# Node run of a graph network: the residual addition done by TensorE into the bank, and a copy by ScalarE

### What does this kernel compute?

```python
h = relu(layernorm(x)); y = layernorm(h) * ln_gamma + ln_beta       # layer 0
o = y @ cheb_w[0] - y @ cheb_w[2] + cheb_b                          # no messages
h = leaky(o, 0.01)                                                  # then gat_w, mean of heads
x1 = x + leaky(mean_of_heads(h @ gat_w) + gat_b, 0.01)
h = relu(layernorm(x1))                                             # layer 1, no messages
x2 = x1 + layernorm(h) * gamma + beta
```

### What does the change do?

The VectorE stage that adds x1 to bank 5 is taken away. TensorE opens bank 5 with a product of x1 and the identity, and the row of beta is added to it in place of opening the bank. ScalarE gets a stage of lag 5 at tick 4 that waits for the residual and for the store of the buffer's last content, and copies bank 5 to x2.

```diff
-def rows_by(nc, out, paired, weights, beta, W):
+def rows_by(nc, out, paired, weights, beta, W, first=True):
-    nc.tensor.matmul(out, W.ones_row[:], beta.rearrange("a s c -> a (s c)"), start=True, stop=False)
+    nc.tensor.matmul(out, W.ones_row[:], beta.rearrange("a s c -> a (s c)"), start=first, stop=False)
...
@@ vector @@
-                def c(i, r, g):
-                    yield 12
-                    dve.wait_ge(m["residual"], g + 1)
-                    nc.vector.tensor_tensor(x2[:, r], x1[:, r], as_rows(bank(5)), ALU.add).then_inc(m["x2_done"], 1)
-                ring_loop(dve, NODE_GROUPS, [a], [], [h], [b], [scale_b], [c])
+                ring_loop(dve, NODE_GROUPS, [a], [], [h], [b], [scale_b])
@@ tensor @@
                     hold(pe, m["x2_done"], g)
-                    rows_by(nc, bank(5), ybf[:], W.cm1, W.beta_rows[:, 1], W).then_inc(m["residual"], 1)
+                    nc.tensor.matmul(bank(5), W.ident[:], x1[:, r].rearrange("p s c -> p (s c)"), start=True, stop=False)
+                    rows_by(nc, bank(5), ybf[:], W.cm1, W.beta_rows[:, 1], W, False).then_inc(m["residual"], 1)
@@ scalar @@
-                ring_loop(act, NODE_GROUPS, [columns, a], [tabs, base], [mean], [b], [residual], lead=COLUMN_PARTS)
+                def result(i, r, g):
+                    yield 4
+                    act.wait_ge(stored[r], i * 32 + 32)
+                    act.wait_ge(m["residual"], g + 1)
+                    nc.scalar.activation(x2[:, r], as_rows(bank(5)), ACT.Copy).then_inc(m["x2_done"], 1)
+                ring_loop(act, NODE_GROUPS, [columns, a], [tabs, base], [mean], [b], [residual], [result], lead=COLUMN_PARTS)
```

### What did one profiled run look like?

The page is one execution under the profiler, slowest core; times in us unless marked ns, Lnnn a source line. Parts: engine busy times, 40 slices in busy tenths (PEclk is TensorE's granted clock), DMA queues, the critical chain, the costliest instruction groups (busy, mean ns, idle before and its releaser), DMA issues. The chain is left out here.

```text
span 7153.5 us, 72284 instructions
## 1 busy us (share of the span) xinstructions
PE 4200.9 (59%) x15414; PEld 1940.9 (27%) x15414; DVE 4291.1 (60%) x6878; ACT 2413.7 (34%) x5349; POOL 3760.4 (53%) x3646
## 2 busy tenths in 40 slices
PE   7887776666555547775555388588844434553000
PEld 3333444444322222221111244233311111121000
DVE  6665998778555544442000899599944446786443
ACT  0001766555322211111222377233311115564221
POOL 7773014544455556564655234466546545664666
PEclk9988998888676665555665688788865557776555
DMA  4322554444333322222332233233323332222221
GB/s 59 56 39 41 123 130 135 136 132 135 91 80 73 78 56 50 50 49 65 74 77 71 72 113 116 57 81 80 78 81 104 102 93 52 61 64 56 59 66 48
DMA packets 531259, 569.33 MB, mean 80 GB/s; under 512 B 296530, under 2 KB 311000, under 8 KB 529545
## 3 DMA queue, kind: packets, MB, share of 16 engines
q1 hardware_dynamic: 310522, 434.91, 20.9%
q0 software_dynamic: 116816, 104.86, 7.9%
q10 hardware_dynamic: 103840, 28.71, 3.2%
HBM read 328.73 MB, written 303.31 MB: 88 GB/s over the span
## 5 line engine op out<-in xcount | busy, mean ns | idle before, releaser
L1034 POOL DMA_INDIRECT l_got<-d_x,l_near x1176 | 1162.4, 988 | 868.6 <-issue 459.6
L1042 POOL DMA_INDIRECT ln_xd<-d_xt,idsE x392 | 393.7, 1004 | 823.1 <-PE ps L348 390.6
L729 PE MATMUL ps<-hot_lo,hot_w 128*128 128x512 bf16 x2352 | 563.0, 397 | 90.8 <-issue 87.5
L1034 POOL DMA_INDIRECT p_got<-d_ext,p_near x392 | 378.9, 967 | 325.1 <-DMA p_near<-in_src_rows 207.6
L1034 POOL DMA_INDIRECT p_got<-d_sums,p_near x392 | 398.7, 1017 | 275.7 <-issue 228.2
L615 POOL DMA_INDIRECT d_pos<-place,near x392 | 445.4, 1136 | 180.1 <-issue 117.2
L1034 POOL DMA_INDIRECT p_got<-d_h,p_near x392 | 377.5, 963 | 284.3 <-DMA p_near<-d_ls 159.5
L2274 POOL DMA_INDIRECT out<-fi_res,fi_near x392 | 381.7, 974 | 247.4 <-issue 176.8
L1208 DVE TENSOR_TENSOR_SCAN p_sums<-same,p_sums,ps 65x1024 f32<-65x1024 f32 (+1 forms) x98 | 229.6, 2343 | 449.3 <-remote 224.4
L1706 POOL TENSOR_TENSOR at_own<-at_hd,at_al 128x1024 f32<-128x1024 f32 x49 | 188.9, 3856 | 374.0 <-ACT at_al L1800 317.6
L1465 DVE SCALAR_TENSOR_TENSOR et_hid<-et_hid 128x512 f32<-128x512 f32 x49 | 34.1, 695 | 581.1 <-ACT et_hid L1489 362.6
(11 more groups left out here) (375 smaller groups left out, 10997.8 us busy)
## 6 DMA issues: line engine op xcount, KB each, us to landing
d_x<-ln_x SPq DMA_DIRECT2D x196, 256.0 KB
l_xd<-d_x SPq DMA_DIRECT2D x147, 256.0 KB
d_ext<-ln_ext SPq DMA_DIRECT2D x98, 264.0 KB
d_xt<-in_x_wide ACTq DMA_DIRECT2D x49, 520.0 KB
ln_x<-in_x SPq DMA_DIRECT2D x98, 256.0 KB
d_h<-ln_hb SPq DMA_DIRECT2D x98, 256.0 KB
d_x<-l_x SPq DMA_DIRECT2D x98, 256.0 KB
out<-d_x SPq DMA_DIRECT2D x49, 512.0 KB
```

The costliest lines, as they stand in the source:

```text
L729: last = nc.tensor.matmul(bank(h), hot_w[:, r, k], hot_lo[:, r, 512 * h:512 * h + 512], start=False, stop=False)
L1034: nc.gpsimd.indirect_dma_start(out=out[:, q], out_offset=None, in_=source, in_offset=bass.IndirectOffsetOnAxis(ap=ids[:, q:q + 1], axis=0) ...
L1042: nc.gpsimd.indirect_dma_start(out=out[:, q], out_offset=None, in_=source, in_offset=bass.IndirectOffsetOnAxis(ap=ids[:, g, q:q + 1], axis=0),
```

### How fast was the old version?

| what | value |
|---|---|
| time, median of 3 runs | 7146.33 us (7135.52 to 7147.61) |
| the profiled execution's own time | 7155.42 us |
| its span | 7153.5 us |
| node run, first to last addition of x1 and residual | 736.5 to 1897.9 us |
| 740 to 1880 us: TensorE matmul busy | 795.67 us of 1140 |
| the same: VectorE busy | 943.89 us |
| the same: ScalarE busy | 703.05 us |
| the same: GpSimd busy | 422.35 us |
| the same: granted TensorE clock, share of full | 0.87 |
| the same: DMA engines' busy share | 0.46 |

### What was expected?

It took the loop from one h to the next, through TensorE's products and ScalarE, to set the turn: 16.7 us, 4.4 us more, 430 us in 98 turns, plus 50 us for a lower clock, giving 7630 us (7470 to 7850).

### What happened to the run time?

The kernel now needs 5.0% more time.

| | kernel before | changed kernel |
|---|---|---|
| time, median | 7140.09 us (10 runs) | 7497.15 us (9 runs) |
| ratio to before, 95% interval | | 1.0500 (1.0475 to 1.0524) |
| finished h of one group to the next, mean over the node run | 12.01 us | 15.57 us |
| granted TensorE clock, 900 to 1700 us | 0.87 | 0.87 |
| VectorE idle before the second norm's reciprocal, 900 to 1700 us | 7.9 us in 65 turns | 284.2 us in 51 turns |

The turn is taken from the first and last start of VectorE's operation that makes h: before 702.8 to 1867.8 us, after 673.0 to 2183.3 us, each divided by 97. The difference, 3.56 us, times 98 turns is 349 us; the medians differ by 357 us. Behind the last start of h the two traces are alike, 5285.7 and 5286.4 us. So the loss lies in the node run.

A forecast was written before the change was run, and what follows sets the result against it.

The forecast's parts named there:

- direction: Whole kernel: slower, chance 0.94; within 0.2% 0.02; faster by over 0.2% 0.04.
- mechanism: Node run: the loop from h through TensorE's products and ScalarE sets the turn; the change makes it 4.4 us longer.
- the place of the wait: ScalarE's new copy waits for the residual ahead of the second norm's root; VectorE's reciprocal moves from 3.2 to 10.0 us after h.
- From the end of h to the copy: Changed turn, first stretch: about 6.2 us of products up to the residual, 1.5 us more for the identity.
- Copy, two parts of the mean and root: ScalarE's stretch before VectorE's second-norm reciprocal: 0.6 us copy, 1.4 us for the two parts, 0.3 us root.
- A lower clock: Node run: TensorE idle for a larger share, its granted clock of 0.87 may fall; 0.5 us a turn, 50 us.
- From the second norm's reciprocal to the root of the first, and on to the next h: End of the turn: VectorE needs 1.7 us to the first norm's variance, then 5.0 us from its root to next h.
- The identity product as a cost of its own: TensorE, between h and the residual: two passes of 742 ns, 1.5 us a turn.
- VectorE's share: VectorE's addition runs beside ScalarE's copy and root, so removing it shortens the loop hardly at all.
- The other side of the forecast: Node run: slack between turns hides ScalarE's wait, VectorE keeps its 1.74 us a turn, 6975 us; faster had chance 0.04.

### Why was the prediction right, and where its terms were off?

**The main cause.** ScalarE's new copy stands at tick 4 of its turn (ticks give the order in which an engine issues the work of one turn) and waits for the residual. TensorE computes the residual behind the product of the mean, and that product waits for h. Behind the copy in ScalarE's fixed order stand the two parts of the mean and the root of the second norm, and VectorE can't go on without that root: its idle time before the reciprocal is 284.2 us between 900 and 1700 us, where it was 7.9 us. With that one copy moved from tick 4 to tick 8, behind the root, the kernel's ratio to the one before fell from 1.0500 to 1.0065; with the copy kept at tick 4 and the identity product left out it stayed at 1.0487. The Trainium skill states the rule in "PSUM — Partial Sum Buffer", section "Engine vs sequencer instructions": the queues of ScalarE, VectorE and GpSimd are strict FIFO. The trace agrees: ScalarE was idle for 327.2 us before 51 copies, and the part of the mean that stands behind each copy followed it with 0.0 us idle.

**What was forecast.** The prediction was 7630 us, some 480 us on the 7146 us of the first three runs, within 7470 to 7850 us; measured were 7497.15 us, 357 us more than before, near the lower end. Its direction, its mechanism and the place of the wait held. Its size was a third too large. It had added up one turn of the changed kernel, from the end of one h to the end of the next: 16.7 us, and 0.5 us for a lower clock, 17.2 us in all. Between 900 and 1700 us the traced turn is 15.8 us in the mean (12.4 us in the kernel before), and its stretches, also in the mean, are these:

- *From the end of h to the copy, forecast 7.7 us* (6.2 us of products and 1.5 us for the identity). Measured 7.1 us, 8.1 and 6.7 us in two turns in succession. The term that was too large is the 1.5 us. In the kernel before, VectorE's addition, which waited for the same residual, started 6.5 us after h, so the product made the stretch only 0.6 us longer; by the events of the residual's semaphore it was 6.3 us before and 7.0 us after.
- *Copy, two parts of the mean and root, forecast 2.3 us.* Measured 1.9 us. Of four instructions that don't wait for each other, each started before the one ahead of it had ended (1516.53, 1517.02, 1517.59, 1518.16 us, at durations of 0.60, 0.68, 0.69 us for the first three), so their durations must not be added.
- *A lower clock, forecast 0.5 us.* The granted clock stayed at 0.87. The step that failed is the argument: that TensorE would be idle for a larger share and therefore lose clock. It did become idler (524.39 us busy of 800 in place of 559.00), and kept its clock.
- *From the second norm's reciprocal to the root of the first, and on to the next h, forecast 1.7 and 5.0 us.* Measured 1.8 and 5.0 us.

**The identity product as a cost of its own** was put at its bare duration, 1.5 us a turn. It took 1.58 us (78.8 us in 50 turns), but what it cost depended on what was beside it. With the copy given to VectorE, the product alone made the turn 0.6 us longer than before, by the ratio of 1.0044 only 0.3 us. With the copy at tick 4, moving the product out of the stretch from h to the residual into TensorE's idle time took 15.57 us down to 14.42 us and the ratio from 1.0500 to 1.0295; leaving it out took nothing away (15.71 us, 1.0487), because the granted clock fell from 0.87 to 0.73 and the other four groups of products of the stretch took 7.24 us a turn in place of 5.8. So in the changed kernel the product lies on the path, and the clock is higher with it; the two cancel.

That the fall of the clock made the other products longer is what the rows show: the two levels, 1.2 and 2.4 GHz, are seen in single turns too, where one pair of 512-column passes takes 2.05 us and another 1.02 to 1.10 us. "TensorE: Matmul & The Clock Gate" of the Trainium skill, section "What's actually happening", puts it that "the default state is throttled, and activity releases the throttle". The traces agree in direction, with ScalarE's copy at tick 4 in all three: 0.87 and 0.86 with the product (behind h and in idle time), 0.73 without. The kernel before, with the same products as the one without the identity product, had 0.87 in a turn of 12.01 us; that a longer turn for the same work is what lowered the clock fits, but no run varied the turn's length alone.

**VectorE's share.** The prediction said that taking the addition from VectorE would shorten the loop hardly at all. With the copy at the end of ScalarE's order and the product in TensorE's idle time, the kernel took 1.0028 (0.9994 to 1.0061) of the time before. VectorE's wait for the root of the first norm grew from 33.0 us in 65 turns to 152.8 us in 64, more than the 0.685 us of the addition and the wait of 1.06 us before it. The loop is the same in both kernels: between 900 and 1700 us it took 7.4 us from the end of h to the root of the first norm and 5.0 us from there to the end of the next h in the kernel before, which is the whole turn of 12.4 us, and 7.6 and 5.0 us in this one. The addition stood outside it. The other side of the forecast, 6975 us with 1.74 us a turn given back, showed in no run; none took away the addition and nothing else. VectorE was the busiest engine in the stage, and only 5.0 us of its work a turn are on the path that set it.

One difference stays open: with the copy at the end of ScalarE's order the ratio is 1.0148, with it at tick 8 1.0065. Between 900 and 1700 us the two differ from the end of h to ScalarE's copy of the turned h, 8.0 and 7.5 us in the mean, and not from the first norm's root to the end of the next h, 5.0 us in both, where the late copy stands. What makes the difference was not found.

### What carries over to other kernels?

Before a wait is put into an engine's order, look at what stands behind it there: here a copy of 0.6 us, four ticks too early, cost 2.9 us a turn (15.57 against 12.67 us), since the busiest engine waited for the root behind it, and with the copy four ticks later the whole change cost 0.65% in place of 5.0%. An operation taken from the busiest engine is worth something only if the loop that sets the turn runs through it; find that loop by adding stretches of one turn until they make the whole turn, and take the stretches from several turns. When a product is added to or taken from TensorE, read the granted clock of the stage in both: here the time of the other products moved with it.

### What did the runs show of the hardware?

- Less work for TensorE was slower: with ScalarE's copy at tick 4 and no identity product the kernel took 1.0487 of the time before at a granted clock of 0.73, and with the product in idle time 1.0295 at 0.86.
- ScalarE copied a float32 block of 128x512 from PSUM in 597 ns, VectorE in 692 ns. "Advanced Engine Details and Errata" of the Trainium skill, section "The Read-Write Bubble", says that ScalarE is closer to PSUM. The two durations fit, but they don't show the distance as the cause of all 95 ns: ScalarE's copy of a block of the same size from SBUF took 622 ns, only 25 ns more.
- Independent instructions of ScalarE of 0.60 to 0.69 us each started 0.49 to 0.57 us apart in the trace of the changed kernel, so their recorded durations overlap by about 0.1 us.
